# One operation fewer per quantised tile, and two query spreads placed ahead of a down product, in a four-layer gated cross-attention kernel

## The chip, the cores and the metric

The kernel runs on one core of a Trainium2 chip. The time is the device time of one launch in microseconds (us), as the median of several runs of the whole kernel. The core's engines are called by their short names in the profile: PE (TensorE, matmuls), DVE (VectorE), ACT (ScalarE), POOL (GpSimd) and SP (SyncE, which issues DMAs). Matmul results land in PSUM, which this kernel cuts into eight banks, written `PSQ[0]` to `PSQ[7]`, of 128 partitions by 512 f32 values.

## The reference

The input is `x` of 2 sequences by 512 tokens by 128 channels, and a context of 77 tokens for each sequence. Four layers follow each other; each adds a cross-attention branch and then a feed-forward branch, both scaled by the tanh of a gate:

```python
x = x + tanh(g_xattn[i]) * xattn_i(layernorm(x), ctx)
x = x + tanh(g_ffn[i])   * ffn_i(layernorm(x))
```

Layer 0's attention gathers keys at shifted positions; those of layers 1 to 3 are plain attentions with 16 heads of 8 channels (with masks and biases of their own). The feed-forward parts are mixtures of experts in layers 0, 1 and 3. The one that matters here is layer 2's, a dense product up to 512 channels, a quantised piecewise-linear GELU, and a product down:

```python
def float2fix(x, bits):            # round to multiples of 2**-bits
    s = 2.0 ** bits
    return round(x * s) / s
def pwlin_gelu_basic(x, bits_in, bits_out):
    xq = float2fix(x, bits_in)
    y = interp(xq, linspace(-4, 4, 33), gelu_exact_at_those)
    y = where(xq > 4, xq, where(xq < -4, 0, y))
    return float2fix(y, bits_out)
h = einsum('bsd,df->bsf', x, w1) + b1
h = float2fix(h, 8)
h = pwlin_gelu_basic(h, 8, 8)
h = float2fix(h, 8)
out = float2fix(einsum('bsf,fd->bsd', h, w2) + b2, 8)
```

## The kernel before, in words

Activations lie transposed, 128 channels on the partitions and the 512 tokens of one sequence along the free axis, so nearly every full-size operation is of 128x512. `b` is the sequence (0 or 1). Each engine has a program of its own, written out by hand in the order in which it runs; nothing schedules it. An engine waits at `wait_ge(*signal.after(...))` for a count that another engine's instruction raises with `then_inc`. What stands behind a waiting instruction on its engine waits too. `link(...)` makes an engine wait for its own last instruction.

The layers run one after the other. The code calls the three plain attentions `attention(0)`, `attention(1)` and `attention(2)`, and the feed-forward parts `ffn0` to `ffn3`. The order around the change is `attention(1)`, `ffn2`, `attention(2)`. The norm of a sequence is a chain across engines: `norm_center` (PE, L601) subtracts the mean, `norm_square` (ACT, L1337) squares, `norm_var` (PE, L611) averages, `norm_rstd` (ACT, L1345 and L1347, behind a table load at L1331) takes the inverse root by logarithm and exponential, and `norm_scale` (DVE, L1800) multiplies.

In `ffn2` the 512 hidden channels of a sequence are four tiles, numbered m = 0 to 7 over both sequences. For each tile:

- `ffn2_up` (PE, L1225) multiplies, and `ffn2_scaled` (ACT, L1638) adds the bias and scales by 256 into `hq`.
- `quantise(m)` (DVE) rounds `hq` to a whole number (L2412), finds the breakpoint under it (L2415, into `floored`) and takes the negative distance from it (L2416, into `qt`). Rounding is done by adding a large constant (`MAGIC`, or `MAGIC64` for multiples of 64) and taking it away.
- `gelus(m)` (ACT, L1651 and L1652) evaluates GELU at the two breakpoints.
- `interpolate(m)` (DVE, L2424, L2425, L2426) forms the line between them.
- `rounded(m)` (ACT, L1645 and L1646) rounds the result, and `ffn2_down` (PE, L1232) accumulates the product down in bank 6.

After the fourth down product of a sequence, `finish` (DVE) reads bank 6 with one operation (L2431) and adds the branch to `x` with two more (L2434, L2435). Tiles 0 to 3 are quantised at the end of `attention(1)`; 2 and 3 of them stand on either side of that attention's last residual (L1816 and L1811). Tiles 4 to 7 are quantised inside `ffn2`.

`attention(2)` starts from the query projection (`project_q`, L857, issued inside `ffn2`), whose result ACT turns into `qf` (L1472) and DVE splits into a high and a low bf16 part (`rest`, L1792). PE spreads the queries over four groups of heads, g = 0 to 3, with two matmuls each (`spread_q`, L874 and L875). Groups 0 and 2 go to bank 3 and are read by ACT (L1479), groups 1 and 3 go to bank 6 and are read by DVE (L2103). Then 16 score tiles follow (`scores`, L887, and L895 for the mask), each read by a DVE maximum (L2108). The score tiles of the first sequence use the banks 3, 6, 0 and 1 in turn. `keep_warm(n, bank)` (L625) is n matmuls of 128x512 on a constant whose result nobody reads. `bank6_free` waits until the last feed-forward result in bank 6 has been read.

Of the kernel before, what the change touches and what calls it, by code (L numbers as in the profile page):

```python
# [8 lines left out]
G, HG = 4, 4  # L9
# [49 lines left out]
def bass_flamingo_gated_layers_kernel(nc, xT, g8, const, l0, att, f0, f1, f2, f3, f3big, rows, am_tok, am_T,  # L59
# [5 lines left out]
    with ExitStack() as ctx:  # L65
# [392 lines left out]
        def score_bank(b, u):  # L458

            return PSQ[(3, 6)[u % 2] if b else (3, 6, 0, 1)[u % 4]]  # L460

# [115 lines left out]
        def _(pe):  # L577
# [287 lines left out]
            def spread_q(a, b, g):  # L865

                if g < 2:
                    pe.wait_ge(*qst_ready.after(a, b))
                else:
                    pe.wait_ge(*(qs_dve if g % 2 else qs_act).after(a, b, 0))  # L870
                if (b, g) == (0, 1):
                    bank6_free(2 * a + 2, 0)
                out = PSQ[(3, 6)[g % 2]]
                E.matmul(out, sel_qh[:, g * 128:(g + 1) * 128], high(qf), start=True, stop=False)  # L874
                E.matmul(out, sel_ql[:, g * 128:(g + 1) * 128], q_lo, start=False, stop=True).then_inc(qs_done.sem, 1)  # L875
# [24 lines left out]
            def shift_rows(a, b):  # L900

                if b == 0:
                    keep_warm(8 if a else 5, 2)
                pe.wait_ge(*nst_ready.after(a, b))
# [70 lines left out]
            def attention(a):  # L975
                s = 2 * a + 2
                if a != 2:
                    project_q(a, 0)
                keep_warm(6, 0)
                for g in range(G):  # L980
                    spread_q(a, 0, g)
                for u in range(NT * G):
                    scores(a, 0, u)
                    if u == 2:
                        if a == 1:
                            keep_warm(4, 2)
                        norm_center(s, 1)
                    if u == 9:
                        norm_var(s, 1)
# [246 lines left out]
            def ffn2():  # L1236
# [22 lines left out]
                ffn2_down(1, 2)  # L1259
                keep_warm(4, 0)  # L1260
                ffn2_down(1, 3)

# [521 lines left out]
        def _(dve):  # L1784
# [314 lines left out]
            def queries_spread(a, b, i):  # L2099
                dve.wait_ge(*qs_done.after(a, b, 2 * i + 1))  # L2100
                if (a, b, i) == (0, 1, 0):
                    dve.wait_ge(*amp_ready.after(0))
                V.tensor_copy(qs[b][:, 2 * i + 1, :], PSQ[6]).then_inc(qs_dve.sem, 1)  # L2103

# [48 lines left out]
            def attention(a):  # L2153
# [3 lines left out]
                else:  # L2157
                    dve.wait_ge(*qf_ready.after(a, 0))
                    rest(q_lo, qf, qst_ready.sem)
                queries_spread(a, 0, 0)  # L2160
                queries_spread(a, 0, 1)
# [242 lines left out]
            def quantise(m):  # L2404


                b, j = m // 4, m % 4
                dve.wait_ge(*h256.after(b, j))
                if m:
                    dve.wait_ge(*q2_ready.after((m - 1) // 4, (m - 1) % 4))  # L2410
                n = hq(b, j)
                link(V.tensor_scalar(n, n, MAGIC, -MAGIC, ALU.add, ALU.add))  # L2412
                if m >= 4:
                    dve.wait_ge(*gelu2.after(0, m - 4))
                link(V.tensor_scalar(floored(j), n, -31.5, MAGIC64, ALU.add, ALU.add))  # L2415
                V.scalar_tensor_tensor(qt(j), floored(j), MAGIC64, n, ALU.subtract, ALU.subtract  # L2416
                                       ).then_inc(q2_ready.sem, 1)

            def interpolate(m):
# [4 lines left out]
                link(V.tensor_tensor(d, y01(j, 1), y01(j, 0), ALU.subtract))  # L2424
                link(V.tensor_tensor(d, d, qt(j), ALU.mult))  # L2425
                V.scalar_tensor_tensor(hq(b, j), d, -1.0 / 64, y01(j, 0), ALU.mult, ALU.add).then_inc(sum_ready.sem, 1)  # L2426
# [10 lines left out]
            def ffn2():  # L2437
# [17 lines left out]
                dve.wait_ge(*qf_ready.after(2, 0))  # L2455
                rest(q_lo, qf, qst_ready.sem)
                finish(1, (0,))

# [137 lines left out]
```

## Time and profile before

| what | value |
|---|---|
| median of 3 runs | 596.84 us (596.13 to 597.25) |
| profiled execution, device time | 595.34 us |
| its span in the profile | 593.3 us |
| mean granted TensorE clock | 0.995 |
| PE busy | 538.7 us (91%) |
| DVE busy | 407.6 us (69%) |
| ACT busy | 294.2 us (50%) |
| POOL busy | 37.5 us (6%) |
| chain that ended last | PE 66%, DVE 20%, issue 6%, ACT 5% |

The table gives averages over stages that differ. Busy time of PE holds the matmuls that only keep it busy. In the chain, "issue" is time in which an engine waited for nothing that the profile shows.

### The profile page before, as it was taken

To read this page: it belongs to the slowest core of one execution; us is meant where nothing else is said; L and a number is where in the kernel's file an instruction comes from. 1 tells how busy PE (TensorE), PEld (TensorE's weight loads), DVE (VectorE), ACT (ScalarE), POOL (GpSimd) and SP (SyncE) were. 2 spreads that over 40 slices of the span, in tenths; PEclk is the share of its full clock that TensorE was granted. 3 is DMA by queue.
4 is the path that set the end of the run, shared out by engine and by line. 5 is a ranking of instruction groups with operands and counts; after the bars stand their busy time and mean duration, and the time that the engine had idled before them with its cause. 6 is when DMAs were issued, how large, how long until landed. Compare 5 with 4: busy or idle time off the path is not lost.

```text
span 593.3 us, 8101 instructions
## 1 busy us (share of the span) xinstructions
PE 538.7 (91%) x3022; PEld 220.8 (37%) x3048; DVE 407.6 (69%) x777; ACT 294.2 (50%) x503; POOL 37.5 (6%) x55
## 2 busy tenths in 40 slices
PE   8989999888999999999898888978789899999996
PEld 3334444333344443334333333333333233344342
DVE  2987999869562546677777643399676657578667
ACT  3633513264725256444344754598453545654652
POOL 4000000024200000220221000000000000000000
PEclk9999999999999999998999999999999999999999
DMA  6598670085010000000000000000000000000000
GB/s 195 144 224 191 182 214 3 0 311 248 1 32 1 2 0 1 1 1 0 2 1 1 0 1 1 0 1 2 0 1 0 1 2 1 0 1 19 1 1 18
DMA packets 6200, 26.73 MB, mean 45 GB/s; under 512 B 1354, under 2 KB 2922, under 8 KB 4178
## 3 DMA queue, kind: packets, MB, share of 16 engines
q1 hardware_dynamic: 6162, 26.22, 15.3%
q8 instruction: 24, 0.39, 0.3%
q14 instruction: 14, 0.11, 0.1%
HBM read 25.53 MB, written 0.69 MB: 44 GB/s over the span
## 4 chain that ended last, share of the span: by engine, by line
PE 66%; DVE 20%; issue 6%; ACT 5%; DMA 1%; POOL 1%; DVEq 0%; POOLq 0%; ACTq 0%
PE ps L582 4%; PE ps L580 4%; PE ps L690 4%; PE ps L581 4%; PE ps L586 4%; PE ps L955 4%; PE ps L958 3%; PE ps L589 3%; PE ps L587 3%; PE ps L945 3%; DVE early L2108 3%; PE ps L946 3%; PE ps L601 3%; PE ps L611 2%; PE ps L887 2%
## 5 line engine op out<-in xcount | busy, mean ns | idle before, releaser
L1792 DVE TENSOR_TENSOR work<-work 128x512 bf16<-128x512 f32 x96 | 66.4, 697 | 34.9 <-ACT work L1685 25.8
L1685 ACT ACTIVATE work<-ps,f_sb 128x512 f32<-128x512 f32 x64 | 43.5, 687 | 42.7 <-PE ps L582 42.7
L2108 DVE TENSOR_REDUCE early<-ps 128x4 f32<-128x308 f32 x96 | 40.6, 475 | 25.1 <-PE ps L895 17.3
L580 PE MATMUL ps<-xn,arena 128*128 128x512 bf16 x124 | 48.8, 394 | 1.5 <-DVE work L2373 1.2
L582 PE MATMUL ps<-xn,arena 128*128 128x512 bf16 x127 | 49.7, 391 | 0.1
L581 PE MATMUL ps<-xn_lo,arena 128*128 128x512 bf16 x127 | 48.6, 383 | 0.5 <-issue 0.3
L1508 ACT ACTIVATE work<-ps 77x512 f32<-77x512 f32 x64 | 34.4, 587 | 23.0 <-PE ps L946 23.0
L690 PE MATMUL ps<-work,early 78*32 78x512 bf16 x640 | 41.6, 380 | 2.3 <-DVE work L1889 1.9
L625 PE MATMUL ps<-ones_bf 128*128 128x512 bf16 x158 | 39.9, 391 | 1.0 <-POOL ones_bf L1725 1.0
L945 PE MATMUL ps<-work,early 128*77 128x512 bf16 x96 | 37.0, 385 | 3.5 <-ACT work L1492 3.4
L1624 ACT ACTIVATE work<-ps 128x512 f32<-128x512 f32 x32 | 19.0, 597 | 41.8 <-PE ps L582 41.8
L586 PE MATMUL ps<-work,arena 128*128 128x512 bf16 x93 | 36.4, 391 | 2.4 <-DVE work L2317 1.5
L946 PE MATMUL ps<-work,early 128*77 128x512 bf16 x96 | 36.4, 379 | 0.0
L587 PE MATMUL ps<-work,arena 128*128 128x512 bf16 x92 | 35.6, 387 | 0.5 <-issue 0.5
L1743 POOL TENSOR_TENSOR work<-work 128x512 bf16<-128x512 f32 x24 | 25.0, 1040 | 163.2 <-DVE work L2373 137.7
L2373 DVE TENSOR_TENSOR work<-work,ps 128x512 f32<-128x512 f32 x32 | 22.0, 686 | 19.3 <-ACT work L1624 13.8
L589 PE MATMUL ps<-work,arena 128*128 128x512 bf16 x92 | 34.7, 377 | 0.4 <-DVE work L1792 0.2
L1430 ACT ACTIVATE arena<-ps 128x512 f32<-128x512 f32 x20 | 12.0, 598 | 44.5 <-PE ps L690 44.5
L887 PE MATMUL ps<-early,work 128*128 128x308 bf16 x96 | 26.3, 297 | 7.1 <-DVE early L2108 3.9
L1508 ACT ACTIVATE work<-ps,padT 77x512 f32<-77x512 f32 x32 | 20.9, 681 | 16.3 <-PE ps L948 16.3
L1889 DVE TENSOR_SCALAR work<-work,const_sb 78x4096 bf16<-78x4096 bf16 x20 | 25.4, 1274 | 2.9 <-DMA work<-i_rows 2.8
L955 PE MATMUL ps<-work,early 77*32 77x512 f32 x192 | 25.4, 601 | 0.0
(342 smaller groups left out, 991.9 us busy)
## 6 DMA issues: line engine op xcount, KB each, us to landing
work<-i_rows SPq DMA_DIRECT2D x20, 640.0 KB, 6.0
arena<-f3big SPq DMA_DIRECT2D x1, 4096.0 KB, 21.9
arena<-f SPq DMA_DIRECT2D x1, 3076.0 KB, 11.8
f_sb<-f SPq DMA_DIRECT2D x1, 1160.0 KB, 6.5
arena<-att SPq DMA_DIRECT2D x1, 772.5 KB, 7.3
early<-f SPq DMA_DIRECT2D x1, 514.5 KB, 12.6
x<-xT SPq DMA_DIRECT2D x2, 256.0 KB, 3.4
outT<-x SPq DMA_DIRECT2D x2, 256.0 KB, 2.0
```

Source lines behind the costliest of these rows:

```text
L580: E.matmul(out, w, high(r), start=start, stop=False)
L581: E.matmul(out, w, r_rest, start=False, stop=False)
L582: return E.matmul(out, high(w_rest), high(r), start=False, stop=stop)
L586: E.matmul(out, high(w_rest), high(r), start=start, stop=False)
L587: E.matmul(out, w, high(r), start=False, stop=False)
L589: return E.matmul(out, w, r_rest, start=False, stop=stop)
L690: last = E.matmul(out[32 * j:32 * j + 32, :], tab[:, b, v, part, g, q, :], oh[:, n % 2, q * T:(q + 1) * T], start=(part, i) == (0, 0), sto ...
L945: E.matmul(out, kt[:, b, n, :], qs[b][:, n // HG, :], start=True, stop=False)
L946: last = E.matmul(out, sel_shift[:, n, :], shift_hi, start=False, stop=a != 0)
L1508: A.activation(pT[:, n % RING, :], PSQ[(b * H + n) % 3][0:M, :], ACT.Exp, **(dict(bias=padT[:, b:b + 1]) if a == 0 else {})).then_inc(pT_r ...
L1792: ins = V.tensor_tensor(out, src, high(src), ALU.subtract)
L2108: V.tensor_reduce(nmx[:, b, t, HG * g:HG * g + HG], score_bank(b, u)[:, 0:HG * M].rearrange("p (h m) -> p h m", h=HG), AX.X, ALU.max, nega ...
```

## The change

Four things differ.

1. `quantise` has two operations in place of three. The separate rounding (L2412) is gone; the breakpoint is found from the unrounded value, and the distance is taken with a constant of `MAGIC` in it, which rounds it and leaves it offset by `MAGIC`. `interpolate` takes that offset off again in its middle operation, which becomes a `scalar_tensor_tensor` in place of a `tensor_tensor`.
2. For the first sequence, the odd groups of spread queries go to bank 2 instead of bank 6, and so do the score tiles that used bank 6. The wait `bank6_free` in `spread_q` goes. Matmuls of `keep_warm` that used bank 2 use bank 5.
3. For `attention(2)`, PE spreads the groups 0 and 1 of the first sequence ahead of the last down product of `ffn2`, and the six `keep_warm` matmuls behind that product are gone.
4. DVE reads group 1 (`queries_spread(2, 0, 0)`) ahead of `finish(1, (0,))` in place of after `finish(1, (1,))`.

```diff
-            return PSQ[(3, 6)[u % 2] if b else (3, 6, 0, 1)[u % 4]]
+            return PSQ[(3, 6)[u % 2] if b else (3, 2, 0, 1)[u % 4]]
+        def query_bank(b, g):
+            return PSQ[(6 if b else 2) if g % 2 else 3]
...
-                if (b, g) == (0, 1):
-                    bank6_free(2 * a + 2, 0)
-                out = PSQ[(3, 6)[g % 2]]
+                out = query_bank(b, g)
...
-                    keep_warm(8 if a else 5, 2)
+                    keep_warm(8 if a else 5, 5)
...
                 if a != 2:
                     project_q(a, 0)
-                keep_warm(6, 0)
-                for g in range(G):
+                    keep_warm(6, 0)
+                for g in range(2 if a == 2 else 0, G):
                     spread_q(a, 0, g)
...
-                            keep_warm(4, 2)
+                            keep_warm(4, 5)
...
                 keep_warm(4, 0)
+                spread_q(2, 0, 0)
+                spread_q(2, 0, 1)
                 ffn2_down(1, 3)
...
-                V.tensor_copy(qs[b][:, 2 * i + 1, :], PSQ[6]).then_inc(qs_dve.sem, 1)
+                V.tensor_copy(qs[b][:, 2 * i + 1, :], query_bank(b, 1)).then_inc(qs_dve.sem, 1)
...
-                queries_spread(a, 0, 0)
+                if a != 2:
+                    queries_spread(a, 0, 0)
                 queries_spread(a, 0, 1)
...
-                n = hq(b, j)
-                link(V.tensor_scalar(n, n, MAGIC, -MAGIC, ALU.add, ALU.add))
                 if m >= 4:
                     dve.wait_ge(*gelu2.after(0, m - 4))
-                link(V.tensor_scalar(floored(j), n, -31.5, MAGIC64, ALU.add, ALU.add))
-                V.scalar_tensor_tensor(qt(j), floored(j), MAGIC64, n, ALU.subtract, ALU.subtract
+                link(V.tensor_scalar(floored(j), hq(b, j), -32.0, MAGIC64, ALU.add, ALU.add))
+                V.scalar_tensor_tensor(qt(j), floored(j), MAGIC - MAGIC64, hq(b, j), ALU.add, ALU.subtract
...
-                link(V.tensor_tensor(d, d, qt(j), ALU.mult))
+                link(V.scalar_tensor_tensor(d, qt(j), MAGIC, d, ALU.subtract, ALU.mult))
...
                 rest(q_lo, qf, qst_ready.sem)
+                queries_spread(2, 0, 0)
                 finish(1, (0,))
```

DVE, three quantised tiles and the interpolation behind them, inside `ffn2`, before (line numbers are those of the kernel before):

```order
L2412 TENSOR_SCALAR work<-work 128x512
L2415 TENSOR_SCALAR work<-work 128x512
L2416 SCALAR_TENSOR_TENSOR arena<-work 128x512
L2412 TENSOR_SCALAR work<-work 128x512
L2415 TENSOR_SCALAR work<-work 128x512
L2416 SCALAR_TENSOR_TENSOR arena<-work 128x512
L2412 TENSOR_SCALAR work<-work 128x512
L2415 TENSOR_SCALAR arena<-work 128x512
L2416 SCALAR_TENSOR_TENSOR arena<-arena,work 128x512
L2424 TENSOR_TENSOR work<-work 128x512
L2425 TENSOR_TENSOR work<-work,arena 128x512
L2426 SCALAR_TENSOR_TENSOR work<-work 128x512
```

and the same place in the changed kernel (its line numbers are its own: L2419 and L2420 are the two operations of `quantise`, L2428 to L2430 those of `interpolate`):

```order
L2419 TENSOR_SCALAR work<-work 128x512
L2420 SCALAR_TENSOR_TENSOR arena<-work 128x512
L2419 TENSOR_SCALAR work<-work 128x512
L2420 SCALAR_TENSOR_TENSOR arena<-work 128x512
L2419 TENSOR_SCALAR arena<-work 128x512
L2420 SCALAR_TENSOR_TENSOR arena<-arena,work 128x512
L2428 TENSOR_TENSOR work<-work 128x512
L2429 SCALAR_TENSOR_TENSOR work<-arena,work 128x512
L2430 SCALAR_TENSOR_TENSOR work<-work 128x512
```

Each tile has one TENSOR_SCALAR fewer, and the middle row of the interpolation has another operation; nothing changed its place.

PE, from the query projection (L857, then L861) to the last spreads, before; L1232 is the down product, L625 the matmuls of `keep_warm`:

```order
L857 MATMUL ps<-xn,arena 128x512
L1232 MATMUL ps<-work,early 128x512 x2
L625 MATMUL ps<-ones_bf 128x512 x4
L1232 MATMUL ps<-work,early 128x512
L625 MATMUL ps<-ones_bf 128x512 x6
L874 MATMUL ps<-work,l_sb 128x512
L875 MATMUL ps<-work,l_sb 128x512
L874 MATMUL ps<-work,l_sb 128x512
L875 MATMUL ps<-work,l_sb 128x512
L874 MATMUL ps<-work,l_sb 128x512
L875 MATMUL ps<-work,l_sb 128x512
L874 MATMUL ps<-work,l_sb 128x512
```

and in the changed kernel (L1234 is the down product, L629 `keep_warm`, L876 and L877 the spreads):

```order
L861 MATMUL ps<-xn,arena 128x512
L1234 MATMUL ps<-work,early 128x512 x2
L629 MATMUL ps<-ones_bf 128x512 x4
L876 MATMUL ps<-work,l_sb 128x512
L877 MATMUL ps<-work,l_sb 128x512
L876 MATMUL ps<-work,l_sb 128x512
L877 MATMUL ps<-work,l_sb 128x512
L1234 MATMUL ps<-work,early 128x512
L876 MATMUL ps<-work,l_sb 128x512
L877 MATMUL ps<-work,l_sb 128x512
L876 MATMUL ps<-work,l_sb 128x512
L877 MATMUL ps<-work,l_sb 128x512
```

Four of the eight spread matmuls moved ahead of the last down product, and the six matmuls behind it are gone.

DVE at the same place, from the low part of the queries (L1792) to the first maxima (L2108), before:

```order
L1792 TENSOR_TENSOR work<-work 128x512
L2431 TENSOR_SCALAR y_tmp<-ps,b2x 128x512
L2434 TENSOR_SCALAR y_tmp<-y_tmp,b2x 128x512
L2435 TENSOR_TENSOR x<-y_tmp,x 128x512
L2103 CAST work<-ps 128x512 x2
L2108 TENSOR_REDUCE early<-ps 128x4 x16
```

and in the changed kernel:

```order
L1796 TENSOR_TENSOR work<-work 128x512
L2107 CAST work<-ps 128x512
L2435 TENSOR_SCALAR y_tmp<-ps,b2x 128x512
L2438 TENSOR_SCALAR y_tmp<-y_tmp,b2x 128x512
L2439 TENSOR_TENSOR x<-y_tmp,x 128x512
L2107 CAST work<-ps 128x512
L2112 TENSOR_REDUCE early<-ps 128x4 x16
```

The first of the two reads of spread queries (CAST) moved ahead of the three operations of `finish`; the second still stands behind them.

## Rows read from the trace of the kernel before

**Rows 1.** First line of the page: the span of the profiled execution.
```profile
span 593.3 us, 8101 instructions
```

**Rows 2.** Busy time by stretch: start:end, length, each engine's busy us (instructions), granted TensorE clock.
```profile
276.00:279.00 3.00, 3.00 (x12) 1.19 (x11) 1.26 (x5) 1.60 (x3) 0.00 (x0) 0.69 0.00 0
279.00:282.00 3.00, 3.00 (x12) 1.10 (x10) 2.29 (x7) 1.47 (x4) 0.00 (x0) 0.74 0.00 0
...
386.00:396.00 10.00, 6.83 (x22) 2.46 (x22) 9.62 (x17) 9.90 (x13) 0.00 (x0) 1.00 0.00 1
405.30:411.00 5.70, 3.70 (x14) 1.26 (x12) 5.49 (x11) 5.67 (x12) 0.00 (x0) 1.00 0.00 0
```

**Rows 3.** Timeline 386 to 391: start, length, engine, line, out<-in, [idle before <-releaser].
```profile
386.81 1.12 PE L973 MATMUL ps<-work,arena 128*128 128x512 f32 x2 [1.20 <-DVE work L2151]
...
388.20 0.75 DVE L1816 TENSOR_SCALAR y_tmp<-ps,arena 128x512 f32<-128x512 f32 x1
...
389.65 0.42 DVE L2412 TENSOR_SCALAR arena<-arena 128x512 f32<-128x512 f32 x1
...
390.10 0.43 DVE L2415 TENSOR_SCALAR arena<-arena 128x512 f32<-128x512 f32 x1
...
390.57 0.69 DVE L2416 SCALAR_TENSOR_TENSOR arena<-arena 128x512 f32<-128x512 f32 x1
```

**Rows 4.** Timeline 393 to 411, VectorE and what its results release on TensorE.
```profile
393.58 0.63 ACT L1347 ACTIVATE rstd<-rstd 128x512 f32<-128x512 f32 x1
...
395.28 0.68 DVE L1800 TENSOR_TENSOR xn<-ps,rstd 128x512 f32<-128x512 f32 x1
...
400.32 0.42 DVE L2412 TENSOR_SCALAR work<-work 128x512 f32<-128x512 f32 x1
...
408.87 0.74 DVE L2431 TENSOR_SCALAR y_tmp<-ps,b2x 128x512 f32<-128x512 f32 x1
...
410.92 1.12 PE L601 MATMUL ps<-x,center_w 128*128 128x512 f32 x2 [1.97 <-DVE x L2435]
```

**Rows 5.** Timeline 397 to 415, ScalarE.
```profile
397.18 0.69 ACT L1638 ACTIVATE work<-ps,b1x 128x512 f32<-128x512 f32 x1 [0.33 <-PE ps L1225]
...
398.04 0.69 ACT L1638 ACTIVATE work<-ps,b1x 128x512 f32<-128x512 f32 x1 [0.17 <-PE ps L1225]
...
405.20 0.63 ACT L1646 ACTIVATE arena<-arena 128x512 f32<-128x512 f32 x1
...
410.51 0.71 ACT L1652 ACTIVATE work<-arena,refl 128x512 f32<-128x512 f32 x1
...
412.08 0.60 ACT L1337 ACTIVATE sq<-ps 128x512 f32<-128x512 f32 x1 [0.86 <-PE ps L601]
...
412.70 1.28 ACT L1331 ACT_TABLE_LOAD   x1
...
414.66 0.69 ACT L1345 ACTIVATE rstd<-ps,eps_col 128x512 f32<-128x512 f32 x1 [0.68 <-PE ps L611]
```

**Rows 6.** Timeline 420 to 428, the hand-over to the third attention.
```profile
420.05 0.68 DVE L1792 TENSOR_TENSOR work<-work 128x512 bf16<-128x512 f32 x1
...
420.82 0.63 ACT L1646 ACTIVATE work<-work 128x512 f32<-128x512 f32 x1
...
421.51 1.12 PE L1232 MATMUL ps<-work,early 128*128 128x512 f32 x2 [1.01 <-ACT work L1646]
...
422.47 1.46 PE L625 MATMUL ps<-ones_bf 128*128 128x512 bf16 x6
...
422.67 0.75 DVE L2431 TENSOR_SCALAR y_tmp<-ps,b2x 128x512 f32<-128x512 f32 x1 [1.94 <-PE ps L1232]
...
423.98 0.69 DVE L2435 TENSOR_TENSOR x<-y_tmp,x 128x512 f32<-128x512 f32 x1
...
426.25 0.69 DVE L2103 CAST work<-ps 128x512 bf16<-128x512 f32 x1 [0.71 <-PE ps L875]
...
427.08 0.29 PE L887 MATMUL ps<-early,work 128*128 128x308 bf16 x1 [0.88 <-DVE work L2103]
```

## The prediction

> **What bounds the kernel now.** I read four views. The page gives the span, 593.3 us [rows 1]; the profiled execution took 595.34 us, 2.0 us more, and the median of the runs shown is 596.84 us, 1.5 us above that. The sum is made on the span, and the same difference is taken off the median. The page's shares (PE 91% busy) say nothing about the change, because it touches one stage of about 40 us, from 386 us (the end of the second attention) to 427 us (the first scores of the third). So the second view is the busy time of stretches in that stage: from 386 to 396 VectorE is busy 9.62 of 10 us and ScalarE 9.90, and from 405.3 to 411 it is 5.49 and 5.67 of 5.70 [rows 2]. Two engines run side by side without a gap and TensorE waits for them. The third view, the chain of waits, goes there mostly through VectorE instructions, one behind the other. The fourth is the timeline, and from it each start below is read. The reader should look in it for the brackets: VectorE's rows of rows 3 have none, so it waited for nothing, and the norm's matmul at 410.92 waited 1.97 us for VectorE [rows 4].
>
> **Quantising in two operations.** Each of the eight tiles loses L2412, 0.42 us long; the next operation starts 0.45 us after it (389.65 to 390.10) [rows 3]. What takes its place costs nothing: the new first operation is of the same kind as L2415 and reads one f32 tile of 128x512 as it does, 0.43 us; the new middle of the interpolation has two f32 tiles, as L2416 (0.69 us) has [rows 3], and the product it replaces has two as well. For that row I allow 0 to 0.05 us per tile.
>
> Tiles 0 and 1 are quantised in the second attention, where VectorE then waits for ScalarE; worth nothing. For tile 2 the cover is the output product of PE: L973 starts at 386.81, takes 1.12, and its reader L1816 could start at 387.97; it starts at 388.20 [rows 3]. So 0.23 of 0.45 us counts. Tile 3 (389.65) counts in full. From there to the second norm's last step at 395.28 VectorE goes without a gap. That step needs ScalarE's L1347, which ends at 393.58 + 0.63 = 394.21 and is not moved, since ScalarE is full [rows 2, 4]. It starts 0.23 + 0.45 = 0.68 us earlier, at 394.60, still 0.4 us after what it needs.
>
> From here the two engines have to be followed apart.
>
> - ScalarE waits 0.33 and 0.17 us for the up products that this norm releases [rows 5]. They come 0.68 us earlier, so these 0.50 us go, with the 0.1 us by which consecutive instructions overlap: ScalarE is 0.6 us earlier, and not more, since then it is full up to 411.2 (410.51 + 0.71) [rows 5].
> - VectorE is 0.68 us earlier at tile 4 (400.32 [rows 4]), and saves 0.45 on each of tiles 4, 5, 6 and 7: 2.5 us at L2431 (408.87), so it could start at 406.4. It reads bank 6, whose last product follows ScalarE's L1646 (405.20 + 0.63), now 405.23. With the product of 1.12 us (as at 421.51 [rows 6]) and 0.1 of hand-over that is 406.45. So L2431 comes 2.4 us earlier; both paths end within 0.1 us.
> - The norm's L601 follows it, 410.92 to 408.5. TensorE is free by then: its nine keep-warm matmuls follow the product just named and take under 2 us. The result is there at 409.6. But ScalarE is still at its last GELU: L1652 goes from 410.51 to 409.91 [rows 5], so the square starts at 410.52 (it was 412.08), the table load at 411.14 (0.62 behind it), and the logarithm L1345 right behind its 1.28 us, at 412.44. It was 414.66: 2.2 us earlier [rows 5]. The variance matmul starts when the square has ended, at 411.1, takes about 1.1 us as the other f32 products do, and is covered.
>
> Behind the logarithm everything is in a row: exponential, scale, query projection, last interpolation, low part of the queries. The saving of item 1 is then 2.2 us at 420.05, which becomes 417.83 [rows 6].
>
> **The two spreads ahead of the last down product.** The low part of the queries ends at 417.83 + 0.68 = 418.51. Spreads 0 and 1 are four matmuls; six of this size take 1.46 us, 0.216 each from start to start [rows 6], so four take 0.87 and PE is free at 419.43. The last down product needs ScalarE's L1646, 420.82 + 0.63 - 2.2 = 419.25 [rows 6]; it could start at 419.3 and starts at 419.43. This is the price of the move: 0.14 us. Its reader L2431 comes 1.16 us later (421.51 to 422.67), at 420.59, and L2435 1.31 behind that (422.67 to 423.98), at 421.90 [rows 6]. What the newly placed read of group 1 takes on VectorE, 0.69 us from about 419.6 to 420.3, lies inside this wait of 1.94 us. Spreads 2 and 3 follow on PE at 420.3 and 420.7 and are done by 421.4. So what is late next is not PE but VectorE: the read of group 3 stands behind the two operations that end `finish`. It starts 0.6 us after L2435, at 422.5, instead of 426.25, and the first scores 0.83 us later, as at 426.25 to 427.08 [rows 6]: 423.34 instead of 427.08. The second part gives 3.74 - 2.2 = 1.5 us.
>
> **Banks.** Cost nothing on the path: the wait for bank 6 in front of the spread ended with L2431 at 423.42 and was covered by the keep-warm matmuls that began at 422.47 and took 1.46 us [rows 6]. In the first and second attention this bank was read long before. The six removed matmuls lay in front of the spreads; their time is in the sum above, and the cover they gave to the clock is in the first rival. From both sides I give the bank changes -0.3 to +0.3 us.
>
> **Sum.** Span 593.3 - 3.7 = 589.6; profiled 595.34 - 3.7 = 591.6; median 596.84 - 3.7 = **593.1 us**. The bounds: the interpolation's operation up to +0.4 (8 x 0.05), banks 0.3 either way, the reading of ScalarE's overlap 0.2, and the median's own scatter of 0.6: 592.2 to 594.2.
>
> **Rivals.**
>
> *The clock falls at the hand-over.* The changed kernel has no keep-warm matmuls behind the last product, and PE idles from about 421.4 to 423.3. For it: at 276 to 282 the granted clock is 0.69 and 0.74 of full [rows 2], which is (0.31 + 0.26) x 3 / 0.5 = 3.4 us at 1.2 GHz instead of 2.4. Against it: PE idled 1.97 us before 410.92, and the stretch around it has 1.00 [rows 2, 4]. A fall of this length costs at most 1.7 us (half of 3.4), less where the maxima of VectorE bound the scores. At 1.7 us the time is 594.8. The Trainium skill has a rule that speaks for this rival: in "TensorE: Matmul & The Clock Gate", under "HAM oscillation — how this bites in real kernels", idle gaps between groups of matmuls make the gate halve the clock again, and each group then begins cold. By that rule the time is this rival's; by the row at 410.92 it is the forecast's, and the trace has gaps of both outcomes.
>
> *ScalarE is the bound all along.* It is busy 9.90 of 10.00 and 5.67 of 5.70 us [rows 2]. Then the shorter quantising gives only the 0.6 us of its waits for the up products, and the spreads their 1.5: 594.7. Against it: ScalarE waited 0.86 us before the square and 0.68 before the logarithm [rows 5], and those are waits on VectorE's path.
>
> *The moved spreads give nothing*, since the second read still stands behind `finish` on VectorE and the scores need both. Then 2.2 us are left: 594.6. Against it: in the trace the second read waits 0.71 us for PE [rows 6], not for VectorE.
>
> *Slower.* The place is again the hole at 421.4, but the clock falls and does not come back for several stretches, because the scores behind it are thin matmuls with gaps. Each us at 1.2 GHz costs up to 0.5, so it decides from 7.4 us of low clock; three falls of 3.4 us cost 5.1 and give 598.2. For it only the one fall in the trace; against it, that one ended after 3.4 us.
>
> **How the numbers follow.** Forecast 57%, clock fall 12%, ScalarE bound 10%, spreads without effect 8%, most of the gain lost in ways I did not see (595.6 to 598.0, within 0.2%) 8%, slower 5%. 0.2%, or 1.2 us, is about what a measurement of this kernel can tell from no change. So faster is 0.57 + 0.12 + 0.10 + 0.08 = 0.87, no change 0.08, slower 0.05. The range runs from 592.1 to 595.2 and takes in the three rivals that end faster; about 13% lies above it, and 5% below.
>
> **What would show it.** Right: no TENSOR_SCALAR of 0.42 us ahead of the breakpoint; the last step of the second norm 0.7 us earlier, the first `finish` 2.4, the logarithm 2.2, the first scores 3.7; the square waits for no matmul but stands right behind a GELU; the second read stands right behind L2435 without a bracket. Wrong: the logarithm moved by 0.6 alone (the second rival); a granted clock under 1.00 between 421 and 430 (the first); the second spread read waiting for PE; or the new middle operation of the interpolation well above 0.69 us, which counts for most of the eight tiles on the path.

## The result and the profile after

The changed kernel took 593.44 us in the median of 20 runs (591.96 to 599.5), the kernel before 597.41 us (596.07 to 603.09, 20 runs). The ratio is 0.9932, with a 95% interval of 0.9910 to 0.9953: 4.0 us less, with 2.8 to 5.4 as the bounds. The prediction was 593.1 us, 3.7 us less. Two later jobs repeated it, on two different chips: ratios 0.9929 (0.9897 to 0.9961) and 0.9937 (0.9899 to 0.9974).

The page of the changed kernel, its first lines, and the chain by engine:

```profile
span 590.7 us, 8100 instructions
...
PE 541.5 (92%) x3042; PEld 220.8 (37%) x3042; DVE 404.2 (68%) x769; ACT 294.0 (50%) x503; POOL 37.5 (6%) x55
...
PE 65%; DVE 18%; ACT 9%; issue 5%; DMA 1%; POOL 1%; DVEq 0%; POOLq 0%; ACTq 0%
```

The span fell by 2.6 us, from 593.3 [rows 1]; VectorE has eight recorded instructions fewer (777 to 769) and is busy 3.4 us less; ScalarE's share of the chain went from 5% to 9%. That is what the shares tell. The places tell more. The stage begins with the normalising of the second attention (a VectorE instruction, L2151, now L2155), and it began 0.18 us earlier after (385.89) than before (386.07). That difference says nothing about the change: two other traces in which this stretch runs the same code began at 386.32 (`after_again`) and 385.54 (`gap_warm`). So in what follows every start is compared as its distance from that instruction. Two rows of the kernel before that are needed here, the first of the stage and the middle operation of an interpolation (a row gives start, length, engine, line, out<-in, [idle before <-releaser]):

```profile
386.07 0.69 DVE L2151 TENSOR_TENSOR work<-ps,work 128x512 f32<-128x512 f32 x1 [5.21 <-ACT work L1521]
...
396.60 0.69 DVE L2425 TENSOR_TENSOR work<-work,arena 128x512 f32<-128x512 f32 x1
```

The timeline of the changed kernel at the places of [rows 3 to 5]:

```profile
385.89 0.69 DVE L2155 TENSOR_TENSOR work<-ps,work 128x512 f32<-128x512 f32 x1 [6.13 <-ACT work L1525]
...
386.95 0.69 DVE L2420 SCALAR_TENSOR_TENSOR arena<-arena 128x512 f32<-128x512 f32 x1
...
387.80 0.75 DVE L1820 TENSOR_SCALAR y_tmp<-ps,arena 128x512 f32<-128x512 f32 x1 [0.15 <-PE ps L975]
...
394.43 0.68 DVE L1804 TENSOR_TENSOR xn<-ps,rstd 128x512 f32<-128x512 f32 x1
...
395.75 0.69 DVE L2429 SCALAR_TENSOR_TENSOR work<-arena,work 128x512 f32<-128x512 f32 x1
...
396.58 1.30 ACT L1642 ACTIVATE work<-ps,b1x 128x512 f32<-128x512 f32 x2
```

```profile
406.19 0.75 DVE L2435 TENSOR_SCALAR y_tmp<-ps,b2x 128x512 f32<-128x512 f32 x1
...
409.66 0.71 ACT L1656 ACTIVATE work<-arena,refl 128x512 f32<-128x512 f32 x1
...
410.27 0.57 ACT L1341 ACTIVATE sq<-ps 128x512 f32<-128x512 f32 x1
...
412.16 0.69 ACT L1349 ACTIVATE rstd<-ps,eps_col 128x512 f32<-128x512 f32 x1
```

VectorE's wait ahead of the stage grew from 5.21 to 6.13 us, which is the two tiles (0 and 1) whose saving is only waited away. L2420 (now the second of two operations) ends at 387.64 and L1820 waits 0.15 us for PE: the cover of tile 2 is used up, as forecast. L1804 (L1800 before) is at 394.43 instead of 395.28. The new middle operation of the interpolation, L2429, takes 0.69 us, as L2425 did: it costs nothing. L1642 has no bracket: the two waits of ScalarE of 0.33 and 0.17 us [rows 5] are gone. L2435 (L2431 before) is at 406.19 instead of 408.87 [rows 4]. The square L1341 starts as the GELU of 409.66 ends, with no bracket, where it had waited 0.86 us for a matmul [rows 5]; the logarithm L1349 is at 412.16 instead of 414.66.

The hand-over to the third attention, which answers to [rows 6]:

```profile
417.55 0.68 DVE L1796 TENSOR_TENSOR work<-work 128x512 bf16<-128x512 f32 x1
...
418.29 0.40 PE L876 MATMUL ps<-work,l_sb 128*128 128x512 bf16 x1 [0.30 <-DVE work L1796]
...
419.19 1.02 PE L1234 MATMUL ps<-work,early 128*128 128x512 f32 x2
419.38 0.69 DVE L2107 CAST work<-ps 128x512 bf16<-128x512 f32 x1 [1.15 <-PE ps L877]
```

```profile
420.24 0.75 DVE L2435 TENSOR_SCALAR y_tmp<-ps,b2x 128x512 f32<-128x512 f32 x1 [0.17 <-PE ps L1234]
...
421.55 0.69 DVE L2439 TENSOR_TENSOR x<-y_tmp,x 128x512 f32<-128x512 f32 x1
422.16 0.68 DVE L2107 CAST work<-ps 128x512 bf16<-128x512 f32 x1
...
422.99 0.29 PE L889 MATMUL ps<-early,work 128*128 128x308 bf16 x1 [1.90 <-DVE work L2107]
```

The low part of the queries (417.55), the first spread (418.29), the last down product (L1234, 419.19), the read of group 1 (419.38, in VectorE's wait), the first operation of finish (420.24), and then L2439 and the second read (L2107 at 422.16) one right behind the other. The first scores (L889) start at 422.99 and waited 1.90 us for that read, not for PE.

As distances from the first instruction of the stage, against the kernel before, in us (the three traces of the changed kernel agree within 0.01 us at each of these places):

| place | predicted | changed kernel |
|---|---|---|
| last step of the second norm (L1804) | -0.68 | -0.67 |
| first operation of the first finish (L2435) | -2.4 | -2.50 |
| square (L1341) | -1.56 | -1.63 |
| logarithm (L1349) | -2.2 | -2.32 |
| first operation of the second finish (L2435) | -2.08 | -2.25 |
| first scores (L889) | -3.74 | -3.91 |

So 3.91 us were won at the first scores, and with the 0.18 ahead of the stage 4.09; but the span is only 2.6 us shorter. The other 1.5 us went later, in the same attention:

```profile
461.40:464.80 3.40, 1.90 (x11) 0.76 (x10) 1.27 (x4) 2.60 (x5) 0.00 (x0) 0.99 0.00 0
464.80:468.20 3.40, 3.40 (x8) 1.42 (x7) 1.35 (x3) 1.19 (x2) 0.00 (x0) 0.51 0.02 5
468.20:471.60 3.40, 2.84 (x14) 1.06 (x16) 3.36 (x4) 2.04 (x4) 0.00 (x0) 1.00 0.00 0
```

These are stretches of 3.4 us, with PE, PEld, DVE, ACT and POOL busy, and the granted clock in the third column from the end. From 464.8 to 468.2 the clock is at 0.51 of full, which is 1.2 GHz for nearly all of that stretch. Ahead of it stands a stretch in which PE was busy 1.90 of 3.40 us.

### The profile page after: what moved, and what is told of

The parts are those of the page before. It is cut to its first block, busy times and chain, and to the rows that moved or that the text cites. A ratio compares the mean times of both kernels' runs of the same rounds, so it can differ in the third digit from the quotient of the medians.

```text
span 590.7 us, 8100 instructions
## 1 busy us (share of the span) xinstructions
PE 541.5 (92%) x3042; PEld 220.8 (37%) x3042; DVE 404.2 (68%) x769; ACT 294.0 (50%) x503; POOL 37.5 (6%) x55
## 4 chain that ended last, share of the span: by engine, by line
PE 65%; DVE 18%; ACT 9%; issue 5%; DMA 1%; POOL 1%; DVEq 0%; POOLq 0%; ACTq 0%
PE ps L584 4%; PE ps L586 4%; PE ps L590 4%; PE ps L585 4%; PE ps L957 4%; PE ps L694 4%; PE ps L960 4%; PE ps L591 3%; PE ps L593 3%; PE ps L947 3%; DVE early L2112 3%; PE ps L948 3%; PE ps L605 2%; PE ps L889 2%; PE ps L615 2%
## 5 line engine op out<-in xcount | busy, mean ns | idle before, releaser
L584 PE MATMUL ps<-xn,arena 128*128 128x512 bf16 x128 | 50.4, 393 | 1.2 <-DVE work L2378 1.2
L586 PE MATMUL ps<-xn,arena 128*128 128x512 bf16 x128 | 50.0, 391 | 0.0
L590 PE MATMUL ps<-work,arena 128*128 128x512 bf16 x96 | 37.6, 392 | 2.4 <-DVE work L2322 1.5
L629 PE MATMUL ps<-ones_bf 128*128 128x512 bf16 x152 | 38.3, 390 | 1.0 <-POOL ones_bf L1729 1.0
L591 PE MATMUL ps<-work,arena 128*128 128x512 bf16 x96 | 37.2, 387 | 0.0
L593 PE MATMUL ps<-work,arena 128*128 128x512 bf16 x96 | 36.2, 377 | 0.2 <-DVE work L1796 0.2
L889 PE MATMUL ps<-early,work 128*128 128x308 bf16 x96 | 26.3, 297 | 8.1 <-DVE early L2112 3.9
L694 PEld LDWEIGHTS ps<-work,early 78*32 78x32 bf16 x640 | 16.1, 96 | 25.1 <-DVE work L1893 8.1
```

Of the source, the lines that this page charges most:

```text
L584: E.matmul(out, w, high(r), start=start, stop=False)
L586: return E.matmul(out, high(w_rest), high(r), start=False, stop=stop)
L590: E.matmul(out, high(w_rest), high(r), start=start, stop=False)
L591: E.matmul(out, w, high(r), start=False, stop=False)
L593: return E.matmul(out, w, r_rest, start=False, stop=stop)
L694: last = E.matmul(out[32 * j:32 * j + 32, :], tab[:, b, v, part, g, q, :], oh[:, n % 2, q * T:(q + 1) * T], start=(part, i) == (0, 0), sto ...
```

## The experiments

Each kernel ran on the same chip as runs of the kernel before. Two measures are given: the ratio of the times, and the distances in the one trace, as in the table above. The second can tell a tenth of a microsecond apart: the stage from 386 to 427 had the full clock in every trace, and places that an edit leaves alone agree within 0.03 us.

### The two halves of the change: quant_only, spreads_only, quant_late_only

`quant_only` is the kernel before with part 1 of the diff alone. `spreads_only` is the changed kernel with part 1 undone:

```diff
-                link(V.tensor_scalar(floored(j), hq(b, j), -32.0, MAGIC64, ALU.add, ALU.add))
-                V.scalar_tensor_tensor(qt(j), floored(j), MAGIC - MAGIC64, hq(b, j), ALU.add, ALU.subtract
+                n = hq(b, j)
+                link(V.tensor_scalar(n, n, MAGIC, -MAGIC, ALU.add, ALU.add))
+                link(V.tensor_scalar(floored(j), n, -31.5, MAGIC64, ALU.add, ALU.add))
+                V.scalar_tensor_tensor(qt(j), floored(j), MAGIC64, n, ALU.subtract, ALU.subtract
```

`quant_late_only` is the kernel before with the new form in `quantise` and `interpolate` where `m >= 4`, and the old one where `m < 4`.

> The kernel before with only the two-operation quantising (and its middle operation of the interpolation); banks, spreads and the keep-warm matmuls as before. Theory, by the prediction's own sum: the logarithm of the norm inside the third feed-forward part comes 2.2 us earlier and nothing behind it changes, so about -2.2 us at the first scores of the third attention, and 595.2 us against 597.4. Rival (ScalarE is the bound all along): -0.6 us. Rival (VectorE alone sets the end): -2.5 us or more.

> The changed kernel with the three-operation quantising put back: banks and early spreads alone. Theory: the last down product starts 0.14 us later than before, and the second spread read stands 0.6 us behind the last operation of finish instead of waiting for the matmuls: -1.5 us at the first scores. Rival (the moved spreads give nothing, since the second read stands behind finish): 0.0 us. Rival (the saving of the two parts overlaps): quant_only and spreads_only together give clearly more or less than the changed kernel's 4 us; the theory says their sum is 3.7.

> The kernel before with the two-operation quantising for tiles 4 to 7 alone (those quantised inside the feed-forward part); tiles 0 to 3 keep three operations. Theory: VectorE reads the first down result 1.8 us earlier (4 x 0.45), which is just when its matmul ends; the square is then no longer held by ScalarE's GELUs but by that matmul or by ScalarE unmoved, about 1.0 us earlier, and the logarithm 1.6 us earlier; so -1.6 us at the first scores. Rival (ScalarE is the bound all along): 0, since no wait of ScalarE for the up products is touched. Rival (VectorE alone): -1.8.

| place, against before | quant_only | quant_late_only | spreads_only | changed kernel |
|---|---|---|---|---|
| first finish | -2.48 | -1.51 | +0.01 | -2.50 |
| square | -1.61 | -0.95 | +0.01 | -1.63 |
| logarithm | -2.30 | -1.51 | +0.01 | -2.32 |
| second finish | -2.29 | -1.51 | +0.08 | -2.25 |
| first scores | -2.29 | -1.50 | -1.58 | -3.91 |
| ratio of times | 0.9953 | 0.9952 | 0.9993 | 0.9932 |
| its interval | 0.9936 to 0.9971 | 0.9933 to 0.9971 | 0.9968 to 1.0018 | 0.9910 to 0.9953 |

The rows behind two of these columns, `quant_late_only` first (its stage begins at 387.62), then `spreads_only` (its stage begins at 386.13):

```profile
412.68 0.57 ACT L1337 ACTIVATE sq<-ps 128x512 f32<-128x512 f32 x1
...
414.70 0.69 ACT L1345 ACTIVATE rstd<-ps,eps_col 128x512 f32<-128x512 f32 x1
```

```profile
421.75 1.02 PE L1234 MATMUL ps<-work,early 128*128 128x512 f32 x2
...
422.81 0.75 DVE L2437 TENSOR_SCALAR y_tmp<-ps,b2x 128x512 f32<-128x512 f32 x1 [0.17 <-PE ps L1234]
...
424.73 0.68 DVE L2107 CAST work<-ps 128x512 bf16<-128x512 f32 x1
...
425.56 0.29 PE L889 MATMUL ps<-early,work 128*128 128x308 bf16 x1 [1.90 <-DVE work L2107]
```

The two halves add up: 2.29 + 1.58 = 3.87 against 3.91. The rival that ScalarE is the bound all along is out. In `quant_late_only` no wait of ScalarE for the up products is touched, and that rival gave 0; it has 1.5 us. Its ratio is as low as that of `quant_only`, but its six runs had a high clock (0.998 in the mean, 0.995 in the runs of before beside them), so the ratio says more than the edit. "VectorE alone" is out too: five tiles' saving on VectorE (0.23 + 5 x 0.45 = 2.5) arrives as 2.5 at the first finish, but as 1.6 at the square, which stands behind ScalarE's GELUs. The expectation for `quant_late_only` was 1.6; what is missing is missing at the first finish already (1.51 for 1.8). There VectorE idles 0.44 us between the second and the third quantised tile, which it does in no other trace:

```profile
403.58 0.69 DVE L2423 SCALAR_TENSOR_TENSOR arena<-work 128x512 f32<-128x512 f32 x1
...
404.72 0.43 DVE L2422 TENSOR_SCALAR arena<-work 128x512 f32<-128x512 f32 x1 [0.44 <-DVE arena L2423]
```

The row names VectorE's own last instruction, which had ended at 404.27; every other engine's result that this tile needs was there before. What it waited for stays open.

`spreads_only` puts the rival of spreads without effect out (-1.58 us for 0.0), but it is clear in the trace only: its ratio has 1 within the interval. Its down product starts at 421.75, which is 0.18 us later than it would, but takes 1.02 us behind other matmuls where it took 1.12 after a gap [rows 6], so its price at the second finish is 0.08.

### Which of the two moves gives the 1.6 us: read_late

The changed kernel with the read of group 1 back in its old place:

```diff
                 rest(q_lo, qf, qst_ready.sem)
-                queries_spread(2, 0, 0)
                 finish(1, (0,))
...
-                if a != 2:
-                    queries_spread(a, 0, 0)
+                queries_spread(a, 0, 0)
                 queries_spread(a, 0, 1)
```

> The changed kernel with VectorE's read of spread group 1 put back behind finish, beside the read of group 3; PE's spreads stay ahead of the last down product. Theory: group 3 shares bank 2 with group 1, so its matmuls wait for that late read, and the first scores come 1.4 us later than in the changed kernel (the distance of the two reads in the kernel before): -2.5 us against before instead of -3.9. So PE's move alone gives 0.2 us and VectorE's the rest. Rival (PE's move is what gives the 1.6 us): the first scores stay where the changed kernel has them.

```profile
426.06 0.68 DVE L2107 CAST work<-ps 128x512 bf16<-128x512 f32 x1
...
426.80 0.40 PE L876 MATMUL ps<-work,l_sb 128*128 128x512 bf16 x1 [2.25 <-DVE work L2107]
...
428.29 0.29 PE L889 MATMUL ps<-early,work 128*128 128x308 bf16 x1 [0.87 <-DVE work L2107]
```

Its stage begins at 389.79. The first scores are 2.51 us earlier than before by distance, against 2.5 expected and 3.91 for the changed kernel; the ratio is 0.9962 (0.9926 to 0.9997). The rows show why: the matmuls of group 3 (L876 at 426.80) had waited 2.25 us for the first read (L2107, 426.06), since they write the bank that it reads. So PE's early spreads are worth 0.2 us without the copy's move. The move of one 0.69 us copy into a wait of VectorE, on top of them, brings the other 1.4. The copy moved alone was not run; its place ahead of `finish` is of use only with the spreads early, since in the kernel before they follow the last down product.

### The banks: banks_only

The kernel before with part 2 of the diff alone.

> The kernel before with the bank changes alone (odd spread groups and their scores on bank 2, keep-warm on bank 5, no wait for bank 6). Theory: 0.0 us at every place of the timeline. Rival (a bank shared by PE and VectorE slows one of them): the maxima or the scores longer, up to 0.3 us in each attention.

All five places lie 0.02 to 0.03 us from those of before, and the maxima have the same mean, 475 ns before and 476 here. The ratio is 0.9995 (0.9950 to 1.0041). The banks cost and give nothing; they only allow the spreads to be early. Its trace has another thing to show: a span of 602.3 us, with the clock low in a stretch far ahead of the change.

```profile
32.00:42.00 10.00, 7.88 (x88) 2.56 (x84) 7.86 (x17) 2.84 (x5) 0.00 (x0) 0.87 1.02 215
42.00:52.00 10.00, 10.00 (x68) 2.65 (x60) 3.86 (x4) 2.20 (x4) 0.00 (x0) 0.50 0.94 202
52.00:62.00 10.00, 10.00 (x86) 3.78 (x86) 4.56 (x7) 2.22 (x4) 0.00 (x0) 0.78 0.25 69
```

Its stage begins 8.9 us later than that of before (394.99 to 386.07), all of it lost there or ahead of it. The span of one trace therefore says little about an edit of this size.

### The hole on PE: gap_warm

```diff
                 for g in range(2 if a == 2 else 0, G):
                     spread_q(a, 0, g)
+                if a == 2:
+                    keep_warm(8, 5)
```

> The changed kernel with 8 keep-warm matmuls behind the last two spreads of the third attention, in the hole of 1.9 us on PE before its first scores. Theory (the hole costs nothing): 0.0 us, the first scores at the same place, and the same falls of the clock elsewhere as in the changed kernel. Rival (the hole makes the clock fall): up to 1.7 us faster than the changed kernel and a higher mean clock.

```profile
420.57 1.89 PE L629 MATMUL ps<-ones_bf 128*128 128x512 bf16 x8
...
422.64 0.29 PE L889 MATMUL ps<-early,work 128*128 128x308 bf16 x1 [0.18 <-DVE work L2109]
```

The hole is filled (L629 for 1.89 us, then 0.18 us idle where 1.90 stood), and nothing else moved: first scores -3.91 as without it, and the clock fell in the later place as in the changed kernel. Its median, 592.35 us, is 1.5 us under that of `after_again` in the same job (593.83), but the two intervals against before overlap (0.9873 to 0.9944 and 0.9897 to 0.9961). In no trace, with or without the hole, is the clock under full between 421 and 430. The hole costs nothing that a trace shows; a small effect on the runs that have no trace is not excluded.

### The later fall: tail_warm

```diff
                     E.matmul(PSQ[5], ones_bf[0:M, :], zT, start=True, stop=True).then_inc(u_done.sem, 1)
+                    if b:
+                        keep_warm(2, 6)
...
                     last.then_inc(wT_done.sem, 1)
+                    if b:
+                        keep_warm(3, 6)
```

> The changed kernel with 2 and 3 keep-warm matmuls in two later holes of PE (0.63 and 0.87 us long, at 462.2 and 463.3 in its trace), where the second sequence's overwritten keys are handled and behind which its clock is at half from 464.7 to 468.1. Theory (these holes are what the fall at 464.7 follows): no granted clock under 1.00 between 460 and 475, a mean clock higher by 0.002 or so over its runs, and 0.5 to 1 us faster than the changed kernel in the median. Rival (the fall has nothing to do with them): the same clock and the same time.

The place in the changed kernel, and below it the same in `tail_warm`, 2.2 us later because its stage begins at 388.05:

```profile
462.88 0.40 PE L928 MATMUL ps<-ident_bf,f_sb 128*32 128x128 bf16 x4 [0.63 <-DVE f_sb L2134]
...
464.14 0.37 PE L937 MATMUL ps<-work,selH 32*128 32x512 bf16 x1 [0.87 <-ACT work L1506]
...
464.69 0.59 PE L948 MATMUL ps<-work,early 128*77 128x512 bf16 x1
...
465.08 0.63 PE L947 MATMUL ps<-work,early 128*77 128x512 bf16 x1
```

```profile
464.25 0.60 PE L629 MATMUL ps<-ones_bf 128*128 128x512 bf16 x2
...
465.06 0.40 PE L930 MATMUL ps<-ident_bf,f_sb 128*32 128x128 bf16 x4 [0.20 <-DVE f_sb L2138]
...
465.38 0.82 PE L629 MATMUL ps<-ones_bf 128*128 128x512 bf16 x3
...
466.86 0.38 PE L952 MATMUL ps<-work,early 128*77 128x512 bf16 x1
```

```profile
462.00:480.00 18.00, 16.24 (x87) 6.71 (x87) 10.79 (x15) 11.03 (x20) 0.00 (x0) 1.00 0.00 1
```

```profile
468.23 0.37 PE L935 MATMUL ps<-work,selH 32*128 32x512 bf16 x1 [0.87 <-ACT work L1502]
```

The last row is of the kernel before: it has the same two holes (0.63 us at 466.96, and this one), and the clock behind them stayed full. In the changed kernel PE idled 0.63 and 0.87 us, and from 464.69 its matmuls take 0.59 and 0.63 us instead of 0.38. In `tail_warm` the holes are filled without delaying anything, the matmuls take 0.38, and the clock from 462 to 480 is 1.00. The square of the next norm in the three kernels, before, changed and `tail_warm`:

```profile
473.24 0.60 ACT L1337 ACTIVATE sq<-ps 128x512 f32<-128x512 f32 x1 [1.25 <-PE ps L601]
```

```profile
470.64 0.60 ACT L1341 ACTIVATE sq<-ps 128x512 f32<-128x512 f32 x1 [1.04 <-PE ps L605]
```

```profile
471.33 0.60 ACT L1345 ACTIVATE sq<-ps 128x512 f32<-128x512 f32 x1 [1.25 <-PE ps L605]
```

By distance it is 3.89 us earlier than before in `tail_warm` (1.91 by the rows, and the stage began 1.98 later), which is all that was won at the first scores; in the changed kernel it is 2.42 earlier. So in this trace the fall costs 1.5 us, which is what the span lacked. It does not cost the same each time: what was won at the first scores and lost again at this square is 1.5, 1.0 and 1.7 us in the three traces of the changed kernel, 1.3 in `gap_warm` and `quant_late_only` and 0.8 in `read_late`.

How often it happens: the fall is there, between 464 and 475, in seven traces of kernels without these five matmuls (the three of the changed kernel, `gap_warm`, `cast_first`, `quant_late_only`, `read_late`), absent in four (before, `quant_only`, `spreads_only`, `banks_only`), and absent in all three traces with them. The holes alone do not bring it, since the four traces without it have them too; filled, it was never there. It is in all six traces of kernels with the new quantising for all tiles, the early spreads and unfilled holes, and in one of the five others with unfilled holes. That leans to the change making it more likely, but eleven traces don't show it, and the runs don't either: the mean granted clock is 0.9934 over 75 runs of before and 0.9925 over 44 of the changed kernel. Over the runs of all kernels, 0.01 of mean clock goes with 4.7 us (+-0.4), so this difference is worth 0.4 us and lies inside the scatter. The median of `tail_warm`, 592.87 us with a ratio of 0.9911 (0.9876 to 0.9946), cannot be told from `after_again` beside it.

The same 4.7 us can take most of the clock's scatter out of the times. An estimate: every run is brought to a mean clock of 0.995 by it, and the mean of a kernel is set against that of the runs of before in its job (+- is twice the standard error). What an edit wins or loses through the clock is largely taken out with the scatter.

| kernel | at equal clock, us | first scores by distance, us |
|---|---|---|
| changed (after_again, after_third) | -4.1 +-0.9, -4.7 +-0.6 | -3.91 |
| quant_only | -2.8 +-0.8 | -2.29 |
| quant_late_only | -1.6 +-1.2 | -1.50 |
| spreads_only | -1.2 +-1.0 | -1.58 |
| read_late | -2.9 +-0.9 | -2.51 |
| banks_only | +0.2 +-1.1 | +0.02 |

The times and the distances say the same for each kernel, the times far less sharply.

### One more move: cast_first, both_moves, both_again

In `cast_first` VectorE reads group 3 ahead of the last two operations of finish:

```diff
-                if a == 2:
-                    finish(1, (1,))
-                else:
+                if a != 2:
                     dve.wait_ge(*qf_ready.after(a, 0))
                     rest(q_lo, qf, qst_ready.sem)
-                if a != 2:
                     queries_spread(a, 0, 0)
                 queries_spread(a, 0, 1)
+                if a == 2:
+                    finish(1, (1,))
```

> The changed kernel with one more move: VectorE reads spread group 3 of the third attention ahead of the two operations that end finish, not behind them. In the changed kernel's trace that group's matmuls end at 421.1 and the read starts at 422.16. Theory: the first scores start about 1.0 us earlier, but the norm's matmul behind the third score tile then waits for finish, so 0.7 us of it is left: about 592.7 against 593.4. Rival (the norm's matmul takes all of it back): 0.0 us.

> The changed kernel with both candidates: the second spread read ahead of the end of finish (cast_first), and the keep-warm matmuls of tail_warm. Theory: -0.7 us for the first (measured in the trace of cast_first at the keep-warm matmuls behind the first half's scores) and -0.5 to -1 for the second, so about 592.0 against 593.4. Rival: the two gains are below what the clock's scatter lets one see, and the median is that of the changed kernel.

> both_moves once more, to see whether it is faster than the changed kernel on another chip or day: about 1.5 to 2.5 us faster than after_third in the median.

> The changed kernel once more, beside the three that follow, so that they are compared within one job. Expected: about -4 us against before; its runs scatter with the mean granted clock, 4.3 us for each 0.01 of it.

> The changed kernel a third time, in the same job as both_again: about -4 us against before.

```profile
427.84 0.69 DVE L2107 CAST work<-ps 128x512 bf16<-128x512 f32 x1
...
428.68 0.29 PE L889 MATMUL ps<-early,work 128*128 128x308 bf16 x1 [0.88 <-DVE work L2107]
...
428.96 0.69 DVE L2438 TENSOR_TENSOR x<-y_tmp,x 128x512 f32<-128x512 f32 x1
...
429.71 1.13 PE L605 MATMUL ps<-x,center_w 128*128 128x512 f32 x2
...
435.24 1.89 PE L629 MATMUL ps<-ones_bf 128*128 128x512 bf16 x8
```

Its stage begins at 392.61. The first scores are 4.94 us earlier than before instead of 3.91, but the norm's matmul (L605) has to wait for the end of finish, and the keep-warm matmuls behind the half's scores (435.24, against 429.20 in the changed kernel, whose stage begins 6.72 us earlier) are 0.68 us earlier than in the changed kernel. Expected were 1.0 and 0.7. The two traces of the same move with the holes filled keep this gain: the next norm's square is 4.58 and 4.59 us earlier than before by distance, against 3.89 in `tail_warm`. The times don't show it: `cast_first` had a median of 596.26 us (ratio 0.9964, 0.9936 to 0.9992, where 592.7 us were expected), and 7 of its 12 runs had a mean clock of 0.984 or less. Of the changed kernel's 44 runs, 2 had, and of the 18 runs below with the same move, 2. Its trace has the low clock from 122.8 to 129.6 and from 150.1 to 153.6, far ahead of the edit; why its runs had it so often stays open. `both_moves` (with the five matmuls of `tail_warm`) had 591.25 us against 593.83 for `after_again` beside it, and in the next job the same code had 593.85 against 593.85, where 1.5 to 2.5 us less were expected. Taken together, 18 runs against 44 of the changed kernel, its median is 0.9979 of it, 0.9954 to 1.0020. So a version that beats the changed kernel by 0.7 us in the trace exists, and that it is faster in the time is not shown.

## Why the prediction was right, by its steps

- **The bound of the stage.** VectorE and ScalarE side by side, with PE waiting: shown by the halves. What was saved on VectorE arrived in full where VectorE set the end (-2.50 at the first finish) and was cut to 1.6 where ScalarE did (the square).
- **Tiles 0 and 1**, worth nothing: VectorE's wait behind them grew by 0.92 us, and no more. **Tiles 2 and 3**, 0.68 us: measured 0.67. **Tiles 4 to 7**: 2.4 at the first finish, measured 2.50. **The interpolation**: 0 to 0.05 us more per tile allowed, none measured (0.69 us in both kernels).
- **PE behind the first finish.** The nine keep-warm matmuls were put under 2 us and took 2.11 (405.99 to 408.10). The norm's matmul started at 408.25, when `x` was ready, so this did no harm.
- **ScalarE's shift** was under-sized: 0.6 us, measured 0.67 (its GELU L1652, now L1656, at 409.66 instead of 410.51, less the 0.18 of the stage's start). The step that failed in size is "0.1 us by which consecutive instructions overlap": it was 0.17 over the two. It makes 0.07 of the 0.12 us by which the logarithm came earlier than forecast.
- **The early spreads** gave 1.58 instead of 1.5. The price of the later down product was put at 0.14 and is 0.08 (`spreads_only`).
- **What the spreads' gain rests on** was told as one thing and is two: the prediction counted it as the gain of PE's move, with the copy on VectorE merely hidden in a wait. `read_late` shows that the copy's place carries 1.4 of the 1.6.
- **The clock.** The rival named the hole at 421.4, and behind that hole the clock stayed full. A fall of the size it priced (at most 1.7 us; 1.5 measured) was in the trace, 43 us later. The prediction had not looked for a place behind the first scores, and this is the step that it lacked: by distance the changed kernel keeps 2.2 to 3.0 us of its 3.91 behind the fall, in its three traces.
- **The median.** 3.7 predicted, 4.0 measured, and with the clock's scatter of some microseconds between runs that agreement is closer than the measurement allows. The kernel before stood at 596.84 us by three runs when the forecast was made, and at 597.41 by twenty. The bounds don't follow from the terms listed with them, which add up to 592.0 to 594.6 and not 592.2 to 594.2. So the agreement of the medians is in part luck; the distances, up to the first scores, are what confirms the sum.

## What to carry to other kernels

When two engines are full side by side, follow each edit on both paths and take the later one at every hand-over; a saving can arrive whole at one place and cut at the next. A read that frees a bank belongs in the reader's last idle wait ahead of a longer job: with the matmuls moved early and the 0.69 us read left behind, 1.4 of 1.6 us were lost. Where single runs differ by more than the effect, compare distances between two instructions in the traces, and look at the granted clock before a span is believed.

## What the runs showed of the hardware

The mean granted clock of single runs of one and the same kernel on one core ranged from 0.983 to 1.0, and the time with it: the 12 runs of `after_third` took 592.1 to 594.5 us at 0.992 to 0.995 and 597.8 to 600.3 at 0.983 to 0.985. Away from the program's end, a fall in the traces lasted 3.4 us as a rule, 6.8 in three traces, and 17 us in one (`banks_only`, from about 39 to 56). With the holes of 0.63 and 0.87 us on PE filled by five matmuls, the fall behind them was in none of three traces; unfilled, it was in 7 of 11. The Trainium skill says in "TensorE: Matmul & The Clock Gate", under "HAM oscillation — how this bites in real kernels", that a matmul kernel whose groups of matmuls stand apart by waits for DMA has its clock halved again by each wait, so that the next group starts at the low clock. The waits of its example are longer than the holes told of here, so it bears on the rival of the hole at 421 less than the prediction had it: the 1.90 us there, with the full clock behind them in every trace that has them, do not go against it. The rows at 464.69, where the clock fell behind holes of 0.63 and 0.87 us, show a fall without such a wait.
